# State-space block with MLP on one core: C times its decay is multiplied by the state straight onto the diagonal part, and the matmuls of a tile are reordered

**Profiler page.** The page is one execution under the profiler, slowest core; times in us unless marked ns, Lnnn a source line. Parts: engine busy times, 40 slices in busy tenths (PEclk is TensorE's granted clock), DMA queues, the critical chain, the costliest instruction groups (busy, mean ns, idle before and its releaser), DMA issues.

```text
span 1818.6 us, 32926 instructions
## 1 busy us (share of the span) xinstructions
PE 1763.6 (97%) x10359; PEld 1480.6 (81%) x10359; DVE 1392.7 (77%) x1503; ACT 1127.5 (62%) x2125; POOL 721.1 (40%) x696
## 2 busy tenths in 40 slices
PE   6999999999999999999999999999999999799998
PEld 5788788888888888878887888888887887678877
DVE  7788868886888778886888688877888688874444
ACT  3788638873788368854887388827885488332221
POOL 1356225541555136512662156414661356323310
PEclk8999999999999999999999999999999999899999
DMA  4233113220232022301331133202330233102201
GB/s 161 97 117 103 42 37 118 103 76 25 90 121 98 6 83 107 121 17 52 110 115 58 35 98 105 97 6 96 112 104 22 71 100 107 45 16 81 78 19 41
DMA packets 58054, 140.42 MB, mean 77 GB/s; under 512 B 7120, under 2 KB 18672, under 8 KB 49840
## 3 DMA queue, kind: packets, MB, share of 16 engines
q1 hardware_dynamic: 58032, 140.13, 23.1%
HBM read 137.49 MB, written 2.62 MB: 77 GB/s over the span
## 4 chain that ended last, share of the span: by engine, by line
PE 75%; issue 11%; DVE 8%; POOL 4%; ACT 1%; SPq 0%; DMA 0%; DVEq 0%; POOLq 0%; ACTq 0%
PE pz L433 7%; PE pz L435 7%; PE pz L434 7%; PE px L433 7%; PE px L435 7%; PE px L434 7%; PE pd L510 6%; PE pw L520 4%; PE pw L499 4%; PE pd L533 4%; PE pd L535 4%; PE pd L534 4%; PE pw L490 3%; DVE ysum L1093 2%; DVE u L982 1%
## 5 line engine op out<-in xcount | busy, mean ns | idle before, releaser
L765 ACT ACTIVATE L<-Ab,a_col 128x128 f32<-128x128 f32 x1024 | 306.9, 388 | 13.4 <-POOL a_col L1385 5.8
L982 DVE SCALAR_TENSOR_TENSOR u<-px,convx,u 128x1022 f32<-128x1022 f32 (+2 forms) x216 | 276.1, 1278 | 26.0 <-DVE u L982 10.0
L433 PE MATMUL pz<-hT_hi,wz_hi 128*128 128x512 f32 (+1 forms) x664 | 272.6, 410 | 0.9 <-DVE u L982 0.9
L433 PE MATMUL px<-hT_hi,wx_hi 128*128 128x512 f32 (+1 forms) x664 | 268.0, 404 | 0.4 <-DVE u L982 0.4
L435 PE MATMUL px<-hT_hi,wx_lo 128*128 128x512 f32 (+1 forms) x664 | 261.5, 394 | 0.0
L435 PE MATMUL pz<-hT_hi,wz_lo 128*128 128x512 f32 (+1 forms) x664 | 260.9, 393 | 0.0
L434 PE MATMUL pz<-hT_lo,wz_hi 128*128 128x512 f32 (+1 forms) x664 | 259.7, 391 | 0.0
L434 PE MATMUL px<-hT_lo,wx_hi 128*128 128x512 f32 (+1 forms) x664 | 259.5, 391 | 0.0
L1018 DVE TENSOR_TENSOR L<-L,G 128x1024 f32<-128x1024 f32 x128 | 168.5, 1355 | 89.8 <-ACT L L777 89.8
L533 PE MATMUL pd<-wo_hi,y_hi 128*128 128x512 f32 x512 | 205.0, 400 | 4.1 <-DVE y_lo L1081 4.1
L294 POOL TENSOR_TENSOR xsd<-xs,w_st 128x384 f32<-128x384 f32 x126 | 102.2, 832 | 252.8 <-DVE xs L1024 252.8
(11 more groups left out here) (166 smaller groups left out, 3649.5 us busy)
## 6 DMA issues: line engine op xcount, KB each, us to landing
Ab<-acum_scr SPq DMA_DIRECT2D x64, 1024.0 KB, 4.6
wx_raw<-in_wpair SPq DMA_DIRECT2D x73, 256.0 KB, 3.0
wz_raw<-in_wpair SPq DMA_DIRECT2D x73, 256.0 KB, 3.1
wo_raw<-in_wo SPq DMA_DIRECT2D x64, 256.0 KB, 2.6
wx_raw<-in_w1T SPq DMA_DIRECT2D x10, 256.0 KB, 2.9
wz_raw<-in_w3T SPq DMA_DIRECT2D x10, 256.0 KB, 2.9
wo_raw<-in_w2T SPq DMA_DIRECT2D x10, 256.0 KB, 2.9
y<-in_hT SPq DMA_DIRECT2D x4, 512.0 KB, 5.9
```

Of the source, the lines that this page charges most:

```text
L433: e.matmul(ps[0:rows, b, :], w_hi[:, k, 0:rows], hT_hi[:, k, t], start=(k == 0), stop=False)
L765: a = e.activation(L[:, h, c, :], Ab[:, h, c * P:(c + 1) * P], ACT.Relu, bias=a_col[:, c, h:h + 1], scale=-1.0)
L982: e.scalar_tensor_tensor(u3[:, :, back:LEN], ps[:, :, 0:LEN - back], w(TAPS - 1 - back), u3[:, :, back:LEN], ALU.mult, ALU.add).then_inc(s ...
```

**Old kernel.**

| | before |
|---|---|
| median time | 1820.05 us |
| the profiled execution's own time | 1820.41 us |
| its span | 1818.6 us |
| TensorE busy | 1763.6 us, 97% |
| VectorE busy | 1392.7 us, 77% |
| ScalarE busy | 1127.5 us, 62% |
| GpSimd busy | 721.1 us, 40% |
| chain that ended last, by engine | TensorE 75%, issue 11%, VectorE 8%, GpSimd 4% |
| granted TensorE clock, mean | 0.991 of full |

**Reference program.**

```python
zxbcdt = hidden_states @ in_proj_w.T            # z, x, B, C, dt; x, B, C go through a 4-tap conv and silu
L = jnp.exp(segment_sum(Ac))
Gm = jnp.einsum('bcihn,bcjhn->bhcij', C, B)
Y_diag = jnp.einsum('bhcij,bcjhd->bcihd', Gm * L, xs)          # xs = x * dt
states = jnp.einsum('bckhn,bhck,bckhd->bchdn', B, decay_states, xs)
new_states = jnp.einsum('bhzc,bchdn->bzhdn', decay_chunk, states)
state_decay = jnp.exp(A_cumsum)
Y_off = jnp.einsum('bckhn,bchdn,bhck->bckhd', C, states, state_decay)
y = (Y_diag + Y_off) + D_res                                   # D_res = D * x
y = y * jax.nn.silu(gate)                                      # gate = z
y = (yg * jax.lax.rsqrt(var + EPS)) * norm_w; y @ out_proj_w.T # var over a group of 1024 channels
# then residual + layernorm, an MLP with LoRA weights, residual + layernorm
```

**Modification.** Before, ScalarE made `e2` = exp of the cumulated decay (per head on its 64 channel partitions), TensorE made S·C in `pw`, VectorE multiplied the two (`y_carried`), and GpSimd added the product to `yt` (`summed`). Now ScalarE writes the exponential for each head on all 128 state partitions (`CTs`, two buffers, the second in the place of half of `y_hi`), GpSimd multiplies C into both (`c_decayed`), and TensorE accumulates S·CTs onto the diagonal part in `pd`, 12 matmuls of 64 columns of weights where there were 6 of 128. `y_direct` then waits for the carried matmuls, and `y_carried` and `summed` are gone. The states' matmuls move behind the last 3 matmuls of the z projection, and each chunk's carried matmuls wait only for their own state. On GpSimd `low_x` moves behind `c_decayed`.

```diff
@@ TensorE
                 for c in range(CH):
                     for h in range(HPT):
                         mm = e.matmul(pd[h * HD:(h + 1) * HD, c, :], xs[:, c, h * HD:(h + 1) * HD], L[:, h, c, :],
-                                      start=True, stop=True)
+                                      start=(c % CPB == 0), stop=False)
             def off(n):
-                e.wait_ge(rec, done(5 * (n + 1)))
-                for b in range(BATCH):
-                    for c in range(NST):
-                        t = (b * CPB + c + 1) * P
-                        mm = e.matmul(pw_st[:, b, c, :], S[:, b, c, :], CT[:, t:t + P], start=True, stop=True)
+                e.wait_ge(cts_ok, done(n + 1))
+                for c in range(NST):
+                    e.wait_ge(rec, done(5 * n + 1 + 2 * c))
+                    for b in range(BATCH):
+                        t = b * CPB + c + 1
+                        for h in range(HPT):
+                            mm = e.matmul(pd[h * HD:(h + 1) * HD, t, :], S[:, b, c, h * HD:(h + 1) * HD], CTs[h][:, t, :],
+                                          start=False, stop=(c == NST - 1))
                 mm.then_inc(pe_off, 1)
...
                     turn(n)
                     project_z(m0 + 1 + j, n0 + j, g + 1)
+                    project_z_end()
                     states(n)
-                    project_z_end()
                     diag(n)
                     off(n)
@@ ScalarE
-            def decay_start(n):
-                e.wait_ge(e2_free, done(n))
+            def decay_start(n, q=None):
+                e.wait_ge(pe_off, done(n))
+                if q is not None:
+                    e.wait_ge(pe_out, done(q))
+                    e.wait_ge(ysum_ok, done(q))
                 for h in range(HPT):
-                    d = slice(h * HD, (h + 1) * HD)
-                    a = e.activation(e2[d, :, :].rearrange("p (b c) n -> p b (c n)", b=BATCH)[:, :, P:LEN],
-                                     Ab[d, h, :].rearrange("p (b t) -> p b t", b=BATCH)[:, :, P:LEN], ACT.Exp)
+                    a = e.activation(CTs[h][:, :, :].rearrange("p (b c) n -> p b (c n)", b=BATCH)[:, :, P:LEN],
+                                     Ab[:, h, :].rearrange("p (b t) -> p b t", b=BATCH)[:, :, P:LEN], ACT.Exp)
                 a.then_inc(e2_ok, 1)
@@ VectorE
+                e.tensor_copy(S[:, :, 0, :], pw_st[:, :, 0, :]).then_inc(rec, 1)
                 decayed(1, pw_st[:, :, 0, :])
-                e.tensor_copy(S[:, :, 0, :], pw_st[:, :, 0, :]).then_inc(rec, 1)
...
-                e.wait_ge(pe_diag, done(n + 1))
+                e.wait_ge(pe_off, done(n + 1))
                 e.wait_ge(y_ok, done(n))
                 e.scalar_tensor_tensor(yt[:, :], xT[:, :], D_sb[:, ds(n, 1)], pd[:, :, :].rearrange("p c n -> p (c n)"),
                                        ALU.mult, ALU.add).then_inc(y_diag, 1)
...
                     recur(n)
+                    silu_z(n + 1, j)
                     y_direct(n)
-                    silu_z(n + 1, j)
                     silu_x(m, n + 1)
-                    y_carried(n)
@@ GpSimd
-            def summed(n):
...
+            def c_decayed(n, g):
+                e.wait_ge(e2_ok, done(n + 1))
+                e.wait_ge(c_ok, done(g + 1))
+                for h in range(HPT):
+                    ev = CTs[h][:, :, :].rearrange("p (b c) n -> p b (c n)", b=BATCH)[:, :, P:LEN]
+                    i = e.tensor_tensor(ev, ev, CT[:, :].rearrange("p (b t) -> p b t", b=BATCH)[:, :, P:LEN], ALU.mult)
+                i.then_inc(cts_ok, 1)
...
                 x_decayed(e, n0)
-
-                def tile(j, decayed=True):
+                c_decayed(n0, g)
+                low_x(m0 + 3)
+
+                def tile(j, end=False):
                     m, n = m0 + 1 + j, n0 + j
-                    low_x(m + 1)
                     exponents(n)
                     low_z(m + 1)
                     low_o(n - 1, j - 1)
-                    summed(n - 1)
-                    if decayed:
+                    if not end:
                         x_decayed(e, n)
+                    c_decayed(n, g)
+                    if not end:
+                        low_x(m + 2)
                     gated(n - 1, j - 1)
```

More of the change, by code:

```diff
@@ L118, in build @@
         y = sb("y", [P, TPG, TOK], stack=mix)
+        carry = ExitStack()
+        sb("y_hi_0", [P, TPG, P], F32R, stack=carry)
+        CTs1 = sb("CTs1", [P, CH, P], stack=carry)
+        carry.close()
         y_hi = sb("y_hi", [P, 2, TPG, P], F32R, stack=mix)
@@ L156, in build @@
         pw = ctx.enter_context(nc.psum_tensor("pw", [P, CH, P], F32))
+        CTs = (e2, CTs1)
         pw_st = pw[:, 0:BATCH * NST, :].rearrange("p (b c) n -> p b c n", b=BATCH)
@@ L229, in build @@
         y_diag = sem("y_diag_written")
-        e2_off = sem("carried_part_ready")
         ylo_ok = sem("y_lo_ready")
@@ L243, in build @@
         wexp_ok = sem("state_decay_exponent_ready")
-        y_add = sem("y_summed")
         y_ok = sem("y_gated")
-        e2_free = sem("e2_free")
+        cts_ok = sem("C_decayed_ready")
         rstd_ok = sem("rstd_ready")
@@ L573, in group @@
                 e.wait_ge(ms_ok, done(g * CH))
-                e.wait_ge(e2_off, done(n0))
+                e.wait_ge(rec, done(5 * n0))
                 e.wait_ge(dt_cp, done(4))
@@ L589, in wait_turn @@
                     e.wait_ge(g_ok, done(g + 1))
-                    e.wait_ge(e2_off, done(n0 + k))
+                    e.wait_ge(rec, done(5 * (n0 + k)))
                 with e.Fori(1, TPG) as j:
@@ L608, in group @@
                     project_z(m0 + TPG + 1, n0 + TPG, g + 1)
+                    project_z_end()
                 states(n)
-                if not last:
-                    project_z_end()
                 diag(n)
@@ L624, in group @@
                 e.wait_ge(wo_lo_ok, done(n + 1))
-                e.wait_ge(e2_off, done(n + 1))
                 e.wait_ge(y_diag, done(n + 1))
@@ L748, in tanh_c @@
                 e.wait_ge(tapsc, done(3 * (g + 1)))
-                e.wait_ge(pe_off, done(g * TPG))
+                e.wait_ge(cts_ok, done(g * TPG))
+                e.wait_ge(pe_g, done(g))
                 e.activation(CT[:, :], u[:, :], ACT.Tanh).then_inc(th_c, 1)
@@ L913, in group @@
                     tanh_x(m + 1, (g + 1) * CH - 1)
-                    decay_start(n)
+                    decay_start(n, (g + 1) * CH)
             with e.Fori(0, GROUPS - 1) as g:
@@ L970, in _ @@
             for s in (h_lo_ok, wdt_lo_ok, par_ok, sp, dt_cp, taps, tapsc, x_ok, c_ok, z_ok, btok_ok, g_ok, xs_ok, rec,
-                      gl_ok, y_diag, e2_off, ylo_ok, ylo_early, m_blo, m_flo, ysum_ok, ms_ok, acc_ok, ln_st, ln_mv, ln_ve, ln_ok, m_xlo, m_m1, m_m3,
+                      gl_ok, y_diag, ylo_ok, ylo_early, m_blo, m_flo, ysum_ok, ms_ok, acc_ok, ln_st, ln_mv, ln_ve, ln_ok, m_xlo, m_m1, m_m3,
                       m_m2, m_si, m_g, m_glo, m_r):
@@ L1042, in decayed @@
                                     ALU.mult).then_inc(rec, 1)
+                e.tensor_copy(S[:, :, 0, :], pw_st[:, :, 0, :]).then_inc(rec, 1)
                 decayed(1, pw_st[:, :, 0, :])
-                e.tensor_copy(S[:, :, 0, :], pw_st[:, :, 0, :]).then_inc(rec, 1)
-                e.wait_ge(rec, done(5 * n + 1))
+                e.wait_ge(rec, done(5 * n + 2))
                 e.tensor_tensor(S[:, :, 1, :], S[:, :, 1, :], pw_st[:, :, 1, :], ALU.add).then_inc(rec, 1)
@@ L1058, in y_direct @@
                                        ALU.mult, ALU.add).then_inc(y_diag, 1)
[L1060 to L1065, removed]
-            def gate_last(n):
[L1069 to L1073, removed]
+            def gate_last(n):
+                e.wait_ge(y_diag, done(n + 1))
                 e.tensor_tensor(y[:, TPG - 1, :], y[:, TPG - 1, :], yt[:, :], ALU.mult).then_inc(y_ok, 1)
@@ L1244, in group @@
                     silu_x(m, n + 1)
-                y_carried(n)
                 gate_last(n)
                 if not last:
+                    e.wait_ge(x_ok, done(m + 1))
                     prepare_early(g)
@@ L1273, in group @@
                         norm1(c - 1)
-                if not last:
-                    e.wait_ge(ysum_ok, done((g + 1) * CH))
-                    e.sem_inc(e2_free, 1)
                 if last:
@@ L1360, in _ @@
         def _(e):
-            for s in (c_half, wx_lo_ok, wz_lo_ok, wo_lo_ok, xsd_ok, acol_ok, wexp_ok, y_add, y_ok, e2_free, rstd_ok, ln_r, m_lo1,
+            for s in (c_half, wx_lo_ok, wz_lo_ok, wo_lo_ok, xsd_ok, acol_ok, wexp_ok, y_ok, cts_ok, rstd_ok, ln_r, m_lo1,
                       m_lo3, m_lo2, m_z):
@@ L1390, in exponents, with gated @@
                                 ALU.subtract).then_inc(wexp_ok, 1)
-            def summed(n):
-                e.wait_ge(y_diag, done(n + 1))
[L1395 to L1403, removed]
+            def c_decayed(n, g):
[5 more added lines that the diff above has]
+                i.then_inc(cts_ok, 1)
```

(4 more changed lines are left out.)

**After the run.** The kernel now needs 6.4% more time.

The changed kernel takes 1937.76 us (median of 4 runs, 1935.8 to 1938.45) where the kernel before took 1821.15 us in the runs beside it: a ratio of 1.0638, 95% interval 1.0622 to 1.0653. It is slower by 6.4%, 117 us.

What follows compares the result with a forecast made beforehand. The prediction took TensorE, busy 97% of the span, to bound the kernel, with a lengthened loop through GpSimd, ScalarE and VectorE deciding the change. It summed 1820 + 115 + 10 = 1945 us, range 1905 to 1980.

Steps and rivals of the forecast that it cites:

- The loop grows by 3.7 - 1.4 = 2.3 us, to 19.0 us.: GpSimd between xsd and gating: two new multiplications, 3.7 us, less 1.4 us of slack, lengthen each tile's interval to 19.0 us.
- The sum of the two parts of y on GpSimd: On GpSimd, 1.86 us, removed by the change; claimed to lie in an idle gap outside the loop.
- Seven intervals a group, less 2.7 us of slack in the first tile, plus 1 us: Tiles inside a group: 16 us growth, first-tile slack used up, 1 us back: 14 to 15 us a group, 115 over eight.
- The extra 1 us: At TensorE, a group: about 1 us comes back because the last carried matmuls wait for GpSimd.
- GpSimd being late at a group's end holds the output projection, 10 us.: Between groups: late GpSimd work delays the output projection, estimated at 10 us more in all.
- States behind the whole z projection save a switch, 0.2 us a tile, 13 us in all.: On TensorE: the new order saves a switch between two kinds of matmul, 0.2 us a tile, 13 us in all.
- VectorE loses a multiplication that nobody waited for: On VectorE: a 0.95 us multiplication goes away, and nobody waited for it.
- The way to the other side: ScalarE's idle time absorbs the late a_col, TensorE stays fed, only saved switches remain: 1806 us; chance of faster 0.10.

**Why the prediction was right.**

The forecast was 1945 us (1905 to 1980), slower with a chance of 0.87; the kernel takes 1937.76 us, 6.4% more than before.

The main cause: GpSimd's two multiplications of C by the decay, 3.66 us a tile, stand between xsd (the decayed xs of a tile) and the copy into a_col for the next tile, in a loop over GpSimd, ScalarE and VectorE that had 1.3 us of slack. The interval between two tiles' xs went from 16.68 to 18.83 us, and inside the groups of tiles that is 100.5 of the 117.7 us by which the span grew. Moving only the 0.2 us copy into a_col ahead of the multiplications brought the time back to 1843.87 us; leaving the multiplications out brought it to 1820.7 us, the time before.

The loop, added up from the traces (us, start to start, middle of a group; last digits are rounded). "Half" is the changed kernel with the multiplication for one of the two heads only, "added work" the kernel before with 2.04 us of idle multiplications on GpSimd at the same place:

| part of the loop | before | changed | half | added work |
|---|---|---|---|---|
| xs (VectorE) to xsd (GpSimd) | 1.29 | 1.30 | 1.30 | 1.30 |
| xsd to a_col (GpSimd) | 5.16 | 8.88 | 6.94 | 7.33 |
| a_col to exponents of L (ScalarE) | 1.63 | 0.37 | 0.57 | 0.36 |
| exponents to L times G (VectorE) | 6.01 | 6.01 | 6.00 | 6.01 |
| L times G to next xs (VectorE) | 2.59 | 2.28 | 2.28 | 2.28 |
| interval | 16.68 | 18.83 | 17.08 | 17.27 |

Point by point:

- "The loop grows by 3.7 - 1.4 = 2.3 us, to 19.0 us." It grew by 2.15, to 18.83 us. GpSimd's part grew by 3.72 us, the multiplications and a gating (y times silu of z) of 2.58 instead of 2.39 us, which overlap a little in the trace. The slack, a_col lying ready before ScalarE took it, gave back 1.26 us. The step that the forecast did not have is the last: 0.31 us came back because L times G took 2.36 instead of 2.67 us. The sum of the two parts of y on GpSimd, which the change removes and which the forecast called outside the loop, had run until 571.23 us while L times G had begun at 570.78. Where that sum is still made but ends before L times G begins, in the kernel with the added work, L times G takes 2.36 us too. The two other amounts of work follow the same sum: 17.08 us with half of the multiplications, 17.27 us with the added work.
- "Seven intervals a group, less 2.7 us of slack in the first tile, plus 1 us: 14 to 15 us a group, 115 us." It was 12.6 us in most groups, 100.5 us in all. Six of the seven intervals grew by 2.15 us; the first became 0.33 us shorter, 17.00 us, 2.5 us below a growth of 2.15 us, which bears out the 2.7 us nearly. No gating stands ahead of a_col there, and ScalarE waits for the diagonal part's matmuls and not for a_col. The extra 1 us was wrong: a wait of TensorE for the product of C shows once in the whole trace, 0.3 us.
- "GpSimd being late at a group's end holds the output projection, 10 us." The way was right and the size too small: the stretches between groups grew by 16.8 us. The gating of a group's last tile but one now ends 10.2 us behind the last xs instead of 5.3, VectorE's sum of D times x and the diagonal part (`y_direct`), which waits for it, starts at 10.4 us instead of 8.1, and the output projection's first matmul at 16.5 instead of 15.6. That is 0.9 us of the 2 to 3 us a stretch; what makes the rest was not separated. Each stretch takes 77.1 to 77.4 us with none of the product, 78.0 us with half, 79.7 to 80.6 us with all of it, and still 79.3 us with a_col moved ahead, where the gating ends as late, at 10.4 us.
- The loop was put 14.5 us too high and the group's end 6.8 us too low. The two partly cancelled, so the total is nearer than its terms, 1945 against 1937.76 us.
- "States behind the whole z projection save a switch, 0.2 us a tile, 13 us in all." It was not in the sum, and it is a quarter of that at best: with a_col moved ahead TensorE has no waits in the middle of a group and an interval of 16.63 us, against 16.68 before, 0.05 us a tile. One switch is saved, but the diagonal part right behind the states costs most of it again: its matmuls start 1.43 us behind the 12 of the states, where z started 1.26 us behind them. With the multiplications left out the interval is even 16.77 to 17.00 us.
- "VectorE loses a multiplication that nobody waited for": the change without GpSimd's product, which has this saving and all others, is 1.0003 times the kernel before (0.9993 to 1.0013).
- The way to the other side, that ScalarE would absorb the late a_col and the time be 1806 us (1820 - 13 is 1807), did not come: ScalarE waits 2.55 us a tile for a_col.

The list of TensorE's waits in the changed kernel had its largest entry, 37.7 us, for the last state of the recurrence. It was real and no part of the cause: with the states' matmuls back in their old place it fell to 22.8 us, the wait for xsd rose from 17.9 to 50.2 us, and the time stayed at 1936.61 us.

**What to carry to other kernels.**

Before work is moved to an engine that is 40% busy, follow the loop from one tile's product over all engines back to the same product of the next tile, add its durations, and compare it with the tile's interval: work beyond the slack counts in full, once a tile. If it has to go there, first take out of its way the small operation that another engine waits for; here a 0.2 us copy in the right place was worth 94 us. Look also for what the change takes out of the loop. A wait of the main engine is shown to be a cost only when taking it away shortens the interval.

**What the runs showed of the hardware.**

A VectorE operation with both inputs in SBUF was held here while an operation of GpSimd ran. The recurrence's fourth step, S times dec, took 0.42 us in all 64 tiles before, and a median of 1.35 us in the kernel after. VectorE's timeline of the kernel after, the step among its neighbours:

```profile
604.81 0.42 DVE L1054 TENSOR_TENSOR S<-S,pw 128x256 f32<-128x256 f32 x1
605.27 1.37 DVE L1047 TENSOR_TENSOR S<-S,dec 128x256 f32<-128x256 f32 x1
606.67 0.42 DVE L1058 TENSOR_TENSOR S<-S,pw 128x256 f32<-128x256 f32 x1
```

It began 0.2 us behind GpSimd's wx_lo (605.06 to 606.36) and ended 0.28 us behind that one's end; the steps of the same shape beside it, with one input in PSUM, keep their 0.42 us. The Trainium skill has the rule, SBUF — State Buffer, section Who interferes with whom: "A DVE instruction with two SBUF inputs contends with a GpSimd instruction that reads SBUF". The trace agrees with it, 1.37 us against 0.42.

GpSimd is held as well, when VectorE is first. In the changed kernel:

```profile
610.50 1.32 DVE L1004 SCALAR_TENSOR_TENSOR xT<-thx,u 128x1024 f32<-128x1024 f32 x1
610.68 2.29 POOL L1372 TENSOR_TENSOR wo_lo<-wo_raw,wo_hi 128x512 f32 x1
```

The same wo_lo took 1.29 us in the kernel before, where VectorE's operation of that time reads one of its inputs from PSUM (`yt<-xT,D_sb,pd` at 564.82).

More surprising, such a meeting seems to keep itself going. With a_col moved ahead, the first group ran at 18.55 us a tile and the others at 16.63, with the same instructions. Timelines of GpSimd, VectorE and TensorE in that first group:

```profile
110.84 2.35 POOL L1397 TENSOR_TENSOR y<-y,yt 128x1024 f32 x1
...
110.98 2.49 DVE L1047 TENSOR_TENSOR S<-S,dec 128x256 f32<-128x256 f32 x1
113.50 0.42 DVE L1058 TENSOR_TENSOR S<-S,pw 128x256 f32<-128x256 f32 x1
...
113.98 0.32 PE L525 MATMUL pd<-e,S 128*64 128x128 f32 x1 [1.51 <-DVE S L1058]
```

The step began 0.14 us behind the gating and was held through all of it; TensorE waited 1.51 us for the last state, and in the next tile it met the gating in the same way (2.50 us). TensorE waited so in 8 tiles, 11.6 us in all. In the later groups the step starts ahead of the gating (530.36 against 530.58 us) and takes 0.56 us:

```profile
530.58 2.60 POOL L1397 TENSOR_TENSOR y<-y,yt 128x1024 f32 x1
...
530.36 0.56 DVE L1047 TENSOR_TENSOR S<-S,dec 128x256 f32<-128x256 f32 x1
```

What puts the first group into the slow pattern was not tried, and neither was a kernel that keeps the two apart; that the meeting costs the first group most of its 12.6 us is read from the trace alone.
